# Slice stage with a one in the last normalised feature, late weights handed in turned and loaded early

**Profile.** The page is one execution under the profiler, slowest core; times in us unless marked ns, Lnnn a source line. Parts: engine busy times, 40 slices in busy tenths (PEclk is TensorE's granted clock), DMA queues, the critical chain, the costliest instruction groups (busy, mean ns, idle before and its releaser), DMA issues. The chain is left out here.

```text
span 3485.8 us, 41545 instructions
## 1 busy us (share of the span) xinstructions
PE 3258.0 (93%) x13736; PEld 2381.6 (68%) x13736; DVE 2788.6 (80%) x3142; ACT 1603.0 (46%) x1744; POOL 817.4 (23%) x586
## 2 busy tenths in 40 slices
PE   5999999999999998889948999999999999699968
PEld 3666666666666665667737887788878788556658
DVE  6999999999999996447776888888888888667741
ACT  2333343343333433554504666666666676333410
POOL 1555555455464551000020000000000000023302
PEclk9999999999999997999956999999999999889959
DMA  6989998989898891000012999999999999512208
GB/s 247 333 318 329 324 325 324 324 321 323 321 331 323 321 325 54 0 0 0 0 48 111 361 373 353 366 374 362 370 365 362 368 377 375 194 54 82 82 19 296
DMA packets 149648, 883.07 MB, mean 253 GB/s; under 512 B 18777, under 2 KB 41181, under 8 KB 148854
## 3 DMA queue, kind: packets, MB, share of 16 engines
q1 hardware_dynamic: 145894, 870.61, 68.0%
q10 hardware_dynamic: 3600, 10.49, 0.8%
HBM read 855.31 MB, written 25.72 MB: 253 GB/s over the span
## 5 line engine op out<-in xcount | busy, mean ns | idle before, releaser
L564 DVE TENSOR_TENSOR low_b<-panel_b,high_b 125x2000 fp32r<-125x2000 f32 x400 | 895.4, 2241 | 191.0 <-ACT high_b L539 149.3
L539 ACT ACTIVATE high_b<-panel_b 125x2000 fp32r<-125x2000 f32 x400 | 752.0, 1880 | 354.4 <-DMA panel_b<-in_adj_t_dram 323.5
L321 PE MATMUL bank<-panel_a,item_whole 125*128 125x500 f32 x1600 | 738.9, 584 | 11.9 <-PEq L156 11.9
L384 ACT ACTIVATE high_a<-panel_a 125x1000 fp32r<-125x1000 f32 x400 | 412.3, 1036 | 590.2 <-PE bank L328 358.5
L410 POOL TENSOR_TENSOR pool_sums_a<-pool_sums_a,panel_a 125x500 f32<-125x500 f32 x380 | 580.8, 1528 | 437.0 <-DMA panel_a<-in_adj_t_dram 418.8
L457 DVE TENSOR_TENSOR bank<-bank,panel_a 125x1500 f32<-125x1500 f32 x380 | 652.5, 1717 | 0.0
L510 PE MATMUL bank<-high_b,feats_high 125*128 125x500 f32 x1600 | 625.5, 391 | 7.1 <-ACT high_b L539 6.6
L512 PE MATMUL bank<-high_b,feats_low 125*128 125x500 f32 x1600 | 621.8, 389 | 0.0
L447 DVE TENSOR_TENSOR low_a<-panel_a,high_a 125x1000 fp32r<-125x1000 f32 x400 | 571.9, 1430 | 31.9 <-ACT high_a L384 19.3
L326 PE MATMUL bank<-high_a,item_high 125*128 125x500 f32 x800 | 468.2, 585 | 0.0
L321 PEld LDWEIGHTS bank<-panel_a,item_whole 125*128 125x128 f32 x1600 | 298.1, 189 | 230.9 <-issue 205.8
(11 more groups left out here) (332 smaller groups left out, 3005.7 us busy)
## 6 DMA issues: line engine op xcount, KB each, us to landing
panel_a<-in_adj_t_dram SPq DMA_DIRECT2D x400, 1000.0 KB, 6.2
panel_b<-in_adj_t_dram SPq DMA_DIRECT2D x400, 1000.0 KB, 6.8
slice_weights_dram<-weight_t_s SPq DMA_DIRECT2D x80, 250.0 KB, 2.1
weight_o<-slice_weights_dram SPq DMA_DIRECT2D x20, 1000.0 KB, 7.5
stream<-in_x_t_dram ACTq DMA_DIRECT2D x5, 1024.0 KB, 11.6
out_dram<-stream ACTq DMA_DIRECT2D x20, 256.0 KB, 6.0
item_t<-in_item_t_dram SPq DMA_DIRECT2D x5, 1000.0 KB, 21.8
in_raw_w<-in_L_ffn_hy_in_w_dram SPq DMA_DIRECT2D x1, 2304.0 KB
```

What stands on the lines that cost most here:

```text
L321: t = nc.tensor.matmul(sums_t, whole[:, k * WHOLE + q, :], panel[n % slots][0:T, SPLIT + q, :], start=(k == 0 and q == 0), stop=False, ski ...
L384: nc.scalar.activation(high[n % HIGHS][:], panel[n % slots][0:T, 0:SPLIT, :], ACT.Copy).then_inc(high_made, 1)
L539: nc.scalar.activation(high[n % HIGHS][:], panel[n % slots][0:T], ACT.Copy).then_inc(high_made, 1)
L564: nc.vector.tensor_tensor(low[n % LOWS][:], panel[n % slots][0:T], high[n % HIGHS][:].bitcast(F32), ALU.subtract).then_inc(low_made, 1)
```

**Timings so far.**

- median of 3 runs: 3485.17 us (3469.86 to 3487.23)
- profiled execution, its own time: 3487.55 us
- profiled execution, span in the trace: 3485.8 us
- TensorE (PE) busy: 3258.0 us, 93%
- VectorE (DVE) busy: 2788.6 us, 80%
- ScalarE (ACT) busy: 1603.0 us, 46%
- GpSimd (POOL) busy: 817.4 us, 23%
- granted TensorE clock, mean: 0.952 of full speed

**Computes.**

```python
x = x + ffn(layernorm(x))                              # 10000 x 128, layernorm without scale or shift
# inside ffn, with H = 8 heads, P = 64, G = 64 slices, D_INNER = 512
fx = (x @ W_fx.T + b_fx)                               # per head 64 values
xm = (x @ W_x.T + b_x)
sw = softmax((xm @ W_slice.T + b_slice) / temp)        # per token and head, over 64 slices
snorm = sw.sum(over tokens)
st = (sum over tokens of fx * sw) / (snorm + 1e-5)     # 64 slices x 512
ot = hydra(st, hy_in_w, conv, dt, A, D, fcD, norm, hy_out_w)   # a small state-space mixer over the slices
out = (ot spread back to the tokens with sw) @ out_w.T + out_b
```

**Modification.** The last normalised feature is no longer used as such. The row of a tile keeps its first 127 features, and its 128th place holds a constant one. W_x and W_fx have their last column subtracted from the other 127, and the bias put in its place, so bias and count of the slices come out of the same matmuls as the rest. The bias matmuls, the zeroing matmuls and the 129th column go; the sums over tokens are now made with the token rows as the stationary operand and all 512 softmax weights moving, in one bank, which leaves them turned. ScalarE normalises in place of VectorE, with a shift (minus mean times inverse root) that `norm_stats` now makes at each of its four calls. The late weights come in from the host in the layout that they are used in (`laid_out`, outside the time), without transposes but for W_fx, and the mixer's are loaded by DMAs issued in `slice_weights` and waited for in `mixer`. The mixer loses its first exchange between TensorE and VectorE.

```diff
 def norm_stats(nc, m, turn):
...
             inverse_root(nc, link, m["rstd"][:], root[:], var[:], corr[:])
+            link(nc.vector.tensor_tensor(m["shift"][:], m["mean"][:], m["rstd"][:], ALU.mult))
+            link(nc.vector.tensor_scalar(m["shift"][:], m["shift"][:], -1.0, None, ALU.mult))
...
+def slice_weights(nc, m, a):
...
+            sp.dma_start(x_raw[:], a["w_x_h"]).then_inc(loaded, 16)
+            sp.dma_start(s_t[:], a["w_slice_t"]).then_inc(loaded, 16)
+            sp.dma_start(bx[:], a["b_x_h"]).then_inc(loaded, 16)
+            sp.dma_start(t_row[:], a["L1_ffn_temperature"].rearrange("a h b c -> a (h b c)")).then_inc(loaded, 16)
+            sp.dma_start(bs_row[:], a["b_slice_h"]).then_inc(loaded, 16)
+            sp.dma_start(fx_raw[:], a["w_fx_k"]).then_inc(fx_loaded, 16)
+            sp.dma_start(b_fx[:], a["b_fx_k"]).then_inc(fx_loaded, 16)
+            sp.dma_start(m["w_in"][:], a["w_in_t"]).then_inc(m["late_loaded"], 16)
+            sp.dma_start(m["w_mix"][:], a["w_mix_t"]).then_inc(m["late_loaded"], 16)
...
         @block.tensor
         def _(pe):
-            pe.wait_ge(loaded, 16 * (loads + HEADS))
-            for n, (dst, src, r, cc) in enumerate(turns):
-                if n >= 4:
-                    pe.wait_ge(kept, n - 3)
-                nc.tensor.transpose(bank[n % 4][0:cc, 0:r], src, m["ident"][0:r, 0:r]).then_inc(turned, 1)
-            pe.wait_ge(kept, len(turns))
+            pe.wait_ge(reduced, 3)
+            for h in range(HEADS):
+                nc.tensor.matmul(bank[5][:, h * SL:(h + 1) * SL], x_raw[:, h, :], s_t[:],
+                                 start=(h == 0), stop=False, skip_group_check=True)
+            nc.tensor.matmul(bank[5][:, :], last_row[:], bs_row[:], start=False, stop=True, skip_group_check=True
+                             ).then_inc(products, 1)
             pe.wait_ge(temp_ready, 1)
             nc.tensor.matmul(bank[4][:, :], m["ones_row"][:], t_wide[:], start=True, stop=True).then_inc(temp_made, 1)
+            pe.wait_ge(fx_reduced, 2)
+            for k in range(KC):
+                t = nc.tensor.transpose(bank[0][:, k * 128:(k + 1) * 128], fx_raw[:, k, :], m["ident"][:])
+            t.then_inc(fx_turned, 1)
...
+            dve.wait_ge(loaded, 16 * 5)
+            v.tensor_tensor(x_raw[:, :, 0:D - 1], x_raw[:, :, 0:D - 1],
+                            x_raw[:, :, D - 1:D].to_broadcast([HP, HEADS, D - 1]), ALU.subtract).then_inc(reduced, 1)
...
 def slice_tokens(nc, m, scratch):
...
         @block.vector
         def _(dve):
             for k in range(RING):
-                nc.vector.memset(rows[k][:, D:DE], 1.0)
-
-            def normalise(n, r):
-                wait_from(dve, w_turned, n - (RING - 1))
-                nc.vector.tensor_scalar(rows[r][:, 0:D], m["stream"][:, bass.ds(n, 1), :].rearrange("p a d -> p (a d)"),
-                                        m["mean"][:, bass.ds(n, 1)], m["rstd"][:, bass.ds(n, 1)],
-                                        ALU.subtract, ALU.mult).then_inc(rows_ready, 1)
+                i = nc.vector.memset(rows[k][:, D - 1:D], 1.0)
+            i.then_inc(ones_set, 1)
...
                 nc.vector.tensor_reduce(peak[b][:], sums, AXX, ALU.max).then_inc(maxed, 1)
-                if exists(n + 4):
-                    normalise(n + 4, (r + 4) % RING)
...
         @block.scalar
         def _(act):
+            def normalise(n, r):
+                wait_from(act, w_turned, n - (RING - 1))
+                nc.scalar.activation(rows[r][:, 0:D - 1], m["stream"][:, bass.ds(n, 1), 0:D - 1].rearrange("p a d -> p (a d)"),
+                                     ACT.Identity, scale=m["rstd"][:, bass.ds(n, 1)], bias=m["shift"][:, bass.ds(n, 1)]
+                                     ).then_inc(rows_ready, 1)
...
                     nc.scalar.activation(less[q][:], less[q][:], ACT.Exp).then_inc(exped, 1)
+                    if exists(n + 4):
+                        normalise(n + 4, (r + 4) % RING)
...
             def make_logits(n, r):
...
-                for half in range(2):
-                    nc.tensor.matmul(bank[2 + b][0:T, :], m["ones_r"][0:1, 0:T], m["b_logit"][0:1, half, :],
-                                     start=(half == 0), stop=False)
                 pe.wait_ge(kept, n + 1)
-                nc.tensor.matmul(bank[2 + b][0:T, :], norm_t[r % 4][:], m["w_logit"][:], start=False, stop=True
+                nc.tensor.matmul(bank[2 + b][0:T, :], norm_t[r % 4][:], m["w_logit"][:], start=True, stop=True
                                  ).then_inc(logits, 1)
...
             def apply(n, r):
...
-                for k in range(KC):
-                    nc.tensor.matmul(bank[6 + k // 2][:, k % 2 * DE:(k % 2 + 1) * DE], flat[:, k * 128:(k + 1) * 128],
-                                     rows[r % RING][:], start=False, stop=False, skip_group_check=True)
+                nc.tensor.matmul(bank[6][:, :], rows[r % RING][:], flat, start=isinstance(n, int) and n == 0,
+                                 stop=isinstance(n, int) and n == TILES - 1, skip_group_check=True)
...
+def mixer(nc, m):
...
-            for k in range(KC):
-                i = turn(bank[0][:, k * 128:(k + 1) * 128], sums[:, k, 0:D], ident[:])
-            for k in range(KC):
-                i = mm(bank[1][0:1, k * 128:(k + 1) * 128], sums[:, k, D:DE], ident[:], start=(k == 0), stop=True, **loose)
+            for h in range(HEADS):
+                i = mm(bank[2][0:S, h:h + 1], sums_t[:, h * S:(h + 1) * S], ident[:, D - 1:D], start=(h == 0), stop=True, **loose)
+            for h in range(HEADS):
+                i = mm(bank[3][0:S, h * HP:(h + 1) * HP], sums_t[:, h * S:(h + 1) * S], m["w_fx"][:, h * HP:(h + 1) * HP],
+                       start=(h == 0), stop=True, **loose)
             i.then_inc(pe_done, 1)
             pe.wait_ge(dve_done, 2)
-            for h in range(HEADS):
-                i = mm(bank[2][0:S, h:h + 1], n_row[0:1, h * S:(h + 1) * S], ones_row[0:1, 0:1], start=(h == 0), stop=True, **loose)
-            for h in range(HEADS):
-                mm(bank[3][0:S, h * HP:(h + 1) * HP], sums_t[:, h * S:(h + 1) * S], m["w_fx"][:, h * HP:(h + 1) * HP],
-                   start=(h == 0), stop=False, **loose)
-                i = mm(bank[3][0:S, h * HP:(h + 1) * HP], n_row[0:1, h * S:(h + 1) * S], m["b_fx"][0:1, h * HP:(h + 1) * HP],
-                       start=False, stop=True, **loose)
-            i.then_inc(pe_done, 1)
```

More of the change, by code:

```diff
@@ L274, in user_pass @@
         low = [sb(f"low{k}", [T, SPLIT, GT], F32R) for k in range(LOWS)]
-        sums_sb, pool_sums, columns, shift = (
-            sb("sums_sb", [T, ON_DVE, GT]), sb("pool_sums", [T, GT]), sb("columns", [T, GT]), sb("shift", [T, TILES]))
+        sums_sb, pool_sums, columns = sb("sums_sb", [T, ON_DVE, GT]), sb("pool_sums", [T, GT]), sb("columns", [T, GT])
         bank, whole, feats_high, feats_low = m["bank"], m["item_whole"], m["item_high"], m["item_low"]
@@ L373, in normalise @@
                     i = nc.scalar.activation(rows[:, q, :], m["stream"][:, b, :], ACT.Identity, scale=m["rstd"][:, b:b + 1],
-                                             bias=shift[:, b:b + 1])
+                                             bias=m["shift"][:, b:b + 1])
                 i.then_inc(rows_ready, 1)
@@ L582, in common @@
         "stream_all": stream, "stream": stream[0:T],
-        "parts": sb("parts", [T, TILES, 6]), "mean": sb("mean", [T, TILES]), "rstd": sb("rstd", [T, TILES]),
+        "parts": sb("parts", [T, TILES, 6]), "mean": sb("mean", [T, TILES]), "shift": sb("shift", [T, TILES]), "rstd": sb("rstd", [T, TILES]),
         "degree": sb("degree", [T, TILES]), "dinv": sb("dinv", [T, TILES]),
@@ L1068, in slice_weights @@
         sb = lambda n, s: c.enter_context(nc.sbuf_tensor(n + "_w", s, F32))
[L1069 to L1075, removed]
-        bank = m["bank"]
-        row = lambda v: v.rearrange("(a d) -> a d", a=1)
-        turns = [(s_t[:], s_raw[:], SL, HP)]
-        for k in range(KC):
[L1081 to L1087, removed]
-        for h in range(HEADS):
-            turns.append((m["w_out"][:, h, :], o_raw[:, h * HP:(h + 1) * HP], 128, HP))
-        loads = 9 + 2
+        loaded, fx_loaded, step, temp_ready, temp_made, products = (
+            sem("loaded"), sem("fx_loaded"), sem("step"), sem("temp_ready"), sem("temp_made"), sem("products"))
+        x_raw, s_t, bx = sb("x_raw", [HP, HEADS, D]), sb("s_t", [HP, SL]), sb("bx", [HP, HEADS])
+        fx_raw, b_fx = sb("fx_raw", [128, KC, D]), sb("b_fx", [128, KC])
+        reduced, fx_reduced, fx_turned = sem("reduced"), sem("fx_reduced"), sem("fx_turned")
+        t_row, t_wide, bs_row = sb("t_row", [1, HEADS]), sb("t_wide", [1, HS]), sb("bs_row", [1, HS])
+        t_all, last_row = sb("t_all", [128, HS]), sb("last_row", [1, D])
+        bank = m["bank"]
         block = c.enter_context(nc.Block())
@@ new lines, in _ @@
+            sp.dma_start(m["w_mix"][:], a["w_mix_t"]).then_inc(m["late_loaded"], 16)
```

(49 more changed lines are left out.)

145 lines of the change are left out of this document (53 added, 92 removed).

**Effect.** Faster: a run takes 2.7% less time than it did.

The changed kernel takes 3377.39 us (median of four runs, 3371.63 to 3384.0), the kernel before 3483.65 us (median of four) beside it. The ratio of the two medians is 0.9695; the estimate from the single runs is 0.9732, with a 95% interval of 0.969 to 0.9775. Between the medians that is 106 us less, where 85 had been forecast, and 2.6 us under the lower end of the forecast range.

The account below looks back on a forecast made before the run. The last layer's stages run one after the other, with TensorE setting the slice stage's pace; 30 (weights) + 48 (slice) + 8 (mixer) - 1 (shift) = 85 us less, so 3400 us, with a range of 3380 to 3428.

Parts of the forecast that it names:

- The weights stage: Last layer: the load wait falls from 26.0 to 8 us, 73 transposes (some 15 us) to four; saves roughly 30 us.
- the wait: Weights stage: TensorE's 26.0 us until the last weight landed becomes an estimated 8 us for five small loads.
- The slice stage: Last layer, 80 tiles: tile falls from 3.125 to about 2.55 us, 45 us, plus about 3 us of smaller gains.
- the step about the pace: Slice stage: TensorE sets the pace after the change too, about 2.55 us per tile, still above VectorE's need.
- The bias pair: Slice stage: the bias matmuls that go cost 0.75 us of overlapping busy time per tile.
- the new sums: Slice stage: sums over tokens take 1.17 us per tile, the logit matmul's shape, where the old took 1.07.
- the move of the normalisation: Slice stage: one short operation per tile goes from VectorE (2.34 us per tile) to ScalarE (1.26 us).
- The other small gains of the stage: Slice stage: the zeroing matmuls and faster tiles at the cold start give about 3 us more.
- The mixer: Last layer: the exchange that goes and the halved products behind the 8.4 us wait are worth about 8 us.
- The slower case: Slice stage: clock falls to half, tile takes about 5.1 us, 160 us more over 80 tiles; about 3605 us; slower: 0.04.
- The step that failed: Ahead of the last layer: the change acts on the last layer only, but the shift costs about 1 us over four norms.

**Why the prediction was right, and where it failed.**

**The main cause.** Of the 106 us, 87.5 come from the last layer, as the two traces show stage by stage: the slice stage went from 266.3 to 214.7 us, the norm and weights stage from 49.6 to 22.8 us, the mixer from 77.0 to 68.0 us. The largest piece is the pair of bias matmuls that went from each of 80 tiles: with the pair put back into the changed kernel a tile took 3.125 us again, as before the change, instead of 2.56 us, and the slice stage 262.4 us, 47.7 us of the 51.6 that it had gained. Compared at the same granted clock on one chip the whole change is worth 90 us (3451.6 us from two runs against 3361.6 us from four).

**The weights stage: right, a little too high.** It was forecast to save 30 us, by a wait for loads that falls from 26.0 to 8 us and by 73 transposes, 15 us, that go, with 2 us of new steps against them; it saved 26.9. The term that was too large is the wait. The 26.0 us begin at TensorE's last work ahead of the norm; counted from there, the five loads that matter had landed after 11.7 us and not 8, so the wait gave 14.3 us where 18 had been forecast. What stands behind the wait fell from 26.0 to 13.4 us, 12.6 where 13 had been forecast. When the changed kernel was made to wait for all its loads, the stage grew by 14.4 us, so about half of the gain is that 4 MB of weights land behind other work.

**The slice stage: right in size, wrong in the step about the pace.** The forecast said that TensorE still sets the pace after the change, at about 2.55 us per tile, above what VectorE needs. (Its own terms, 0.65 us cut by a sixth, give 2.58 us, and 43 us over 80 tiles instead of 45.) The measured tile is 2.56 us, but TensorE's own work is less: with ScalarE's normalisation merely put ahead of its exponential, a tile took 2.27 us with TensorE busy throughout, and the slice stage 191.5 us. Two errors cancelled. The bias pair was priced at 0.75 us of busy time, the new sums at 0.10 us more than the old, and the net of 0.65 cut by a sixth for overlap; the pair costs 3.125 - 2.27 = 0.86 us of TensorE's time, and the new sums take no longer than the old (0.86 against 0.89 us from start to start). And the move of the normalisation was taken as free because ScalarE had room. It put it behind the exponential in ScalarE's order, and so closed a ring from logits over maximum, subtraction, exponential and normalisation to the turn and to the logits two tiles on, which took 5.17 us for two tiles in the trace. It gave back 23 us of what the matmuls had freed. With the normalisation put back on VectorE the slice stage took 220.9 us, so the move itself is worth 6 us as it was made. The other small gains of the stage, the zeroing matmuls and the cold start, were forecast at 3 us; with the bias pair put back 3.9 us of the gain remained.

The step itself takes 0.477 us on ScalarE where it took 0.336 us on VectorE (127 and 128 columns). The Trainium skill, on the page "ScalarE: Activation LUTs", section "Rules for kernel authors", advises VectorE for additions and multiplications; in time per step the trace of the kernel before agrees. With the step put back on VectorE in the changed kernel it does not: there the step overlapped with GpSimd's scaling in 74 of 80 tiles and took 0.73 us in the median, VectorE was busy for 98%, and the same step on ScalarE, issued earlier, gave the shortest tile.

**The mixer: right.** 8 us were forecast for the exchange and the products that went, 9.0 measured, all of it ahead of VectorE's first step on the counts of the slices (13.5 us from the mixer's start before, 4.5 after).

**The slower case did not come.** The granted clock was to fall in the slice stage when TensorE is no longer always busy. It stayed at 1.00 with TensorE busy for 96.7% of the stretch.

**The step that failed: nothing was to move ahead of the last layer but 1 us for the shift.** There the traces differ by 26 us. The feature stage of the second graph layer, with the same instructions, was 24.9 us shorter, at a granted clock of 0.50 before and 1.00 after; the rest is 4.4 us less in the graph pass behind it and 3.3 us more ahead of it. The profile of before that the forecast started from was a run with the half clock. The kernel before ran at the higher mean clock in 20 of 37 runs (median 3446.7 us) and at the lower in 17 (3475.1 us); the changed kernel had the higher one in all eight of its runs. So some 15 to 20 us between the medians are not the work that was removed. With six matmuls added at the end of TensorE's pause ahead of that stage, the kernel before had the higher clock in twelve of twelve runs, beside 10 of 17 without them, so what TensorE does in that pause bears on the clock. Whether the two short VectorE steps that the change adds to each norm made the half clock rarer is not settled: 6 of 37 runs with them had it, 20 of 43 without, but most of that difference is from one chip. The Trainium skill, on the page "TensorE: Matmul & The Clock Gate", section "What's actually happening", says of a kernel's start that the clock's monitor runs free of the kernel, so that one kernel ramps differently from run to run, and puts the cost of the ramp under 1% of a typical span. In size the runs agree, 24.9 us of 3485.8 are 0.7%; but here it is a whole stage in the middle of the kernel, and that the monitor's phase decides there no run shows.

**What to carry to other kernels.**

Before a step is moved to an engine that has room, look at what stands ahead of it in that engine's order: a step that depends on nothing recent, put behind one that waits for the current tile, joins the ring of waits, and here that cost 23 us, and reordering two lines took them back. Price a small matmul by putting it back: neither its busy time (0.75 us) nor the distance between its starts (0.65 us) gave the 0.86 us that the tile lost by it, since the matmuls beside it took longer as well. A step put on an engine can also take longer than it did elsewhere in the order: the normalisation took 0.34 us on VectorE alone and 0.73 us beside GpSimd's scaling. And before a forecast is compared with a result, look in the parts that the change does not touch: a stage that runs at half clock in one run and at full clock in the next moves the time by more than many changes do.

**What the runs showed of the hardware.**

- A stage of identical instructions took 77.4 us at a granted clock of 0.50 (1.2 GHz) and 52.5 us at 1.00 (2.4 GHz). By the mean clock of single runs it came out one way or the other in runs of one kernel (17 and 20 of 37). In both traces TensorE came out of a pause of about 12 us, at half clock, and had been at half clock for some 50 us before that. With six matmuls in the last 5.2 us of the pause the full clock came in all twelve runs.
- Two matmuls of one row cost 0.86 us of pace per tile, as much as the full logit matmul beside them: that one starts 0.86 us ahead of what follows it (3206.54 to 3207.40 us in the changed kernel's timeline). From start to start the two take 0.65 us; the turns ahead of them and the logit matmul behind them take 0.10 and 0.09 us longer than without them.
- VectorE's normalisation of a tile took 0.34 us in the 86 cases in which GpSimd's scaling did not overlap with it (80 in the kernel before, six with the step put back on VectorE in the changed kernel) and 0.38 to 0.81 us in the 74 in which it did; there it took as long as the overlap and some 0.08 us more.
- The pass over the second graph's 400 panels of 1 MB, the same in all kernels, took from its first to its last rounding step 1112.5 us before, 1108.0 us after and 1093.2 us in the kernel before with the shift alone; over the ten traces it lay between 1091 and 1114 us.
